# Entering the attention layer: rows spread by TensorE instead of DMA, scores between aggregation tiles, maxima beside products

**Profiler page.** How to read it: one execution, slowest core, us unless ns; L and a number is a source line. 1 busy time by engine, 2 the same in 40 slices (tenths; PEclk the granted TensorE clock), 3 DMA queues, 4 the chain that set the end, 5 groups by cost and what they waited for, 6 DMA issues and landing times.

```text
span 1776.4 us, 14398 instructions
## 1 busy us (share of the span) xinstructions
PE 1511.0 (85%) x5660; PEld 894.3 (50%) x5660; DVE 794.8 (45%) x1139; ACT 392.1 (22%) x589; POOL 298.8 (17%) x303
## 2 busy tenths in 40 slices
PE   6688777786997999979999999999999985955566
PEld 2234444443774447734444444456465464625565
DVE  8163777875673113322111154122122163069997
ACT  1122232322222112211001100100101100119875
POOL 2788788200000001100000011000000021000000
PEclk9899898998998999989999999999999996678999
DMA  8996333333231003370300234510010037220111
GB/s 213 231 319 208 96 91 69 99 93 110 94 132 36 0 1 118 87 164 1 124 0 1 67 97 99 105 55 0 0 54 1 1 106 177 78 78 30 44 44 30
DMA packets 58135, 148.98 MB, mean 84 GB/s; under 512 B 18009, under 2 KB 29611, under 8 KB 57046
## 3 DMA queue, kind: packets, MB, share of 16 engines
q1 hardware_dynamic: 26571, 91.75, 17.5%
q0 software_dynamic: 18480, 46.71, 10.5%
q10 hardware_dynamic: 13000, 9.38, 2.0%
HBM read 118.37 MB, written 26.11 MB: 81 GB/s over the span
## 4 chain that ended last, share of the span: by engine, by line
PE 67%; DVE 15%; DMA 9%; ACT 4%; issue 4%; POOL 0%; SPq 0%; DVEq 0%; ACTq 0%; POOLq 0%
PE ps L755 30%; PE ps L838 11%; PE ps L831 10%; PE ps L844 5%; DMA arena<-in_L_gnn_basis 4%; PE ps L728 3%; DVE arena L1545 2%; PE ps L749 2%; DVE arena L1601 2%; DVE arena L1255 2%; DMA arena<-x_resid 2%; DMA conv_in<-arena 1%; ACT arena L1157 1%; ACT arena L1158 1%; DVE arena L1323 1%
## 5 line engine op out<-in xcount | busy, mean ns | idle before, releaser
L755 PE MATMUL ps<-arena 128*125 128x512 f32 x1360 | 621.0, 608 | 16.5 <-DVE arena L1343 10.2
L755 PEld LDWEIGHTS ps<-arena 128*125 128x125 f32 x1360 | 252.7, 192 | 305.4 <-issue 286.9
L635 POOL DMA_INDIRECT edge_table<-arena x160 | 217.0, 1356 | 84.1 <-issue 83.8
L838 PE MATMUL ps<-z_rel,wide 125*125 125x512 f32 x800 | 190.4, 401 | 13.5 <-DMA gate_w<-in_L_gnn_gate_w 11.4
L838 PEld LDWEIGHTS ps<-z_rel,wide 125*125 125x125 f32 x800 | 151.2, 189 | 53.5 <-DMA gate_w<-in_L_gnn_gate_w 12.2
L831 PE MATMUL ps<-arena 125*125 125x512 f32 x400 | 172.0, 592 | 0.0
L983 PE MATMUL ps<-arena 125*125 125x129 f32 x800 | 106.4, 294 | 63.7 <-DVE arena L1601 59.1
L844 PE MATMUL ps<-z_sage,counts 125*125 125x512 f32 x600 | 141.7, 396 | 12.3 <-DVE arena L1446 7.5
L728 PE MATMUL ps<-arena 128*128 128x512 f32 x240 | 117.4, 642 | 35.4 <-DMA arena<-in_L_gnn_basis 25.3
L1255 DVE SCALAR_TENSOR_TENSOR arena<-arena,att 128x1024 f32<-128x1024 f32 x116 | 142.7, 1278 | 7.3 <-DMA arena<-in_L_gnn_basis 7.1
L1036 ACT ACTIVATE arena<-ps 128x500 f32<-128x500 f32 x80 | 46.4, 588 | 413.1 <-PE ps L749 413.1
(11 more groups left out here) (181 smaller groups left out, 1356.0 us busy)
## 6 DMA issues: line engine op xcount, KB each, us to landing
arena<-in_L_gnn_basis SPq DMA_DIRECT2D x120, 512.0 KB, 5.1
x_resid<-arena POOLq DMA_DIRECT2D x30, 250.0 KB, 2.7
arena<-gat_rows SPq DMA_DIRECT2D x12, 625.0 KB, 5.3
adj_weight<-arena ACTq DMA_DIRECT2D x50, 122.1 KB
counts<-adj_count POOLq DMA_DIRECT2D x1, 6103.5 KB, 35.2
arena<-adj_weight SPq DMA_DIRECT2D x2, 2929.7 KB
arena<-x_resid POOLq DMA_DIRECT2D x20, 250.0 KB, 3.2
arena<-in_L_gnn_W POOLq DMA_DIRECT2D x4, 1024.0 KB, 7.7
```

Of the source, the lines that this page charges most:

```text
L635: pool.indirect_dma_start(table_d, bass.IndirectOffsetOnAxis(slot[:, c:c + 1], 0), rec[:, c, :], None, bounds_check=last_slot, oob_is_err= ...
L755: last = pe.matmul(bank, lhsT=hT_tile(g)[:, k, :], rhs=w(k), start=(k == 0), stop=(k == KT - 1))
L838: last = pe.matmul(bank, lhsT=wide[0:P, g % 2, k, r, :], rhs=z_rel[0:P, k, r, s, :], start=(k == 0 and r == 0 and s == 0), stop=(k == NT - ...
```

**Starting point.**

| | us |
|---|---|
| median of 3 runs | 1780.98 |
| profiled execution | 1778.11, span 1776.4, mean granted clock 0.936 of full speed |
| VectorE starts the last tile of the last aggregation | 1479.86 |
| TensorE: scores of the ten tiles | 1498.46 to 1539.8, granted clock 0.50 |
| of that for each tile: transposes, score rows, score columns | 1.10, 1.84, 1.70 |
| TensorE: GAT products | 1539.8 to 1576 |
| VectorE: maxima of two heads | 1565.83 to 1597 |
| attention, first product with counts | 1605.39 |
| end | 1776.4 |

**Computes.**

```python
h = jnp.maximum(_layernorm(x), 0.0)                # x: residual after the last sage layer
hh = jnp.einsum('hif,ni->hnf', W, h)               # 4 heads x 128
logits = a_src . hh[:, src] + a_dst . hh[:, dst]   # per head and edge
logits = jax.nn.leaky_relu(logits, negative_slope=0.2)
seg_max = jax.ops.segment_max(logits.T, src, num_segments=n)
ex = jnp.exp(logits.T - seg_max[src])
denom = jax.ops.segment_sum(ex, src, num_segments=n)
agg = jax.ops.segment_sum(ex / denom[src] * hh[:, dst], src, num_segments=n)
x = x + agg
```

**Modification.** What it does, in the order of the kernel:

- The weights of GAT that the score weights need are loaded a second time, early, and the score weights are made in the products of the second convolution instead of between tiles of the last aggregation.
- In the last aggregation, TensorE transposes each finished tile and makes its score rows (8 x 125) behind the next tile's aggregation. Score columns are no longer made by a product of their own but by transposing the rows.
- ScalarE turns each tile of the counts in place into 0 where there are edges and 2^100 where there are none, once its aggregation is done. The mask and the sum matrix are no longer stored to or read from DRAM.
- Score rows and head rows of heads 0 and 1 are spread over 128 partitions by TensorE (a product with a broadcast column) and copied from PSUM by ScalarE. Heads 2 and 3 still take their head rows by way of DRAM.
- The maxima of heads 0 to 2 are made beside the GAT products; those of head 3 stand inside the attention, one operation in every second of the first twenty tiles. Before, each of these twenty tiles held one.
- Buffers move, so that all of this is held at once.

```diff
-        mask = arena[0:P, 0:6250].bitcast(BF16).rearrange("p (k n) -> p k n", k=NT)
-        total = arena[0:P, 6256:12506].bitcast(BF16).rearrange("p (k n) -> p k n", k=NT)
...
+        total = sums
+        hh = arena[:, 0:NT * HEADS * (LAT + 1)].rearrange("p (t h f) -> p t h f", t=NT, h=HEADS)
+        ad_rows = nc.alloc_sbuf_tensor_at("ad_rows", [128, HEADS, NODES], F32, offset=arena_at + 4 * 5160)
...
+        top = sb("top", [128, HEADS, NT])
+        far = sb("far", [128, 1])
...
+            if l == GAT:
+                at = 22740 + KT * P * t if t < 7 else 47322 + KT * P * (t - 7)
+                return arena[:, at:at + KT * P].rearrange("p (k c) -> p k c", k=KT)
+            return hT[:, g % 2]
+
+        def z_at(l, q):
+
+            return (3 if l == GAT else 2) + q % 2
...
-            sp.wait_ge(agg_mm, agg_before(GAT))
-            sp.wait_ge(sum_stored, 32)
-            move(mask.rearrange("p k n -> p (k n)"), count_d.rearrange("p m c -> p (m c)"), mask_in)
-            move(total, sum_d, total_ready)
-            sp.wait_ge(score_row, 1)
-            sp.dma_start(rows_d[0], score_rows).then_inc(rows_stored, 16)
-            sp.wait_ge(rows_stored, 16)
-            for h in range(HEADS):
-                sp.dma_start(ad_rows[:, h, :], rows_d[0, h].partition_broadcast(128)).then_inc(adrow_in, 16)
-
             def load_head_rows(h):
 
-                sp.wait_ge(top_row, h + 1)
-                sp.dma_start(rows_d[1].rearrange("(v h) (t c) -> h v t c", v=2, t=NT)[h], top_rows[:, h % 2, :]).then_inc(rows_stored, 16)
-                sp.wait_ge(rows_stored, 16 * (h + 2))
-                if h >= 2:
-                    sp.wait_ge(expd, NT * (h - 1))
+                sp.wait_ge(top_row, h - 1)
+                sp.dma_start(rows_d.rearrange("(v h) (t c) -> h v t c", v=2, t=NT)[h], top_rows[:, h % 2, :]).then_inc(rows_stored, 16)
+                sp.wait_ge(rows_stored, 16 * (h - 1))
+                sp.wait_ge(expd, NT * (h - 1))
                 for v in range(2):
-                    sp.dma_start(head_rows[:, h % 2, v, :], rows_d[1, 4 * v + h].partition_broadcast(128)).then_inc(headrow_in[h % 2], 16)
+                    sp.dma_start(head_rows[h % 2][v], rows_d[4 * v + h].partition_broadcast(128)).then_inc(headrow_in, 16)
 
             def store_head(h):
 
                 sp.wait_ge(head_out, h + 1)
                 move(out.rearrange("(t p) f -> p t f", p=P)[:, :, h * LAT:(h + 1) * LAT], selfs[:, :, h * LAT:(h + 1) * LAT], stored)
 
-            load_head_rows(0)
-            load_head_rows(1)
...
-                if l == SAGE2:
-                    pool.wait_ge(split_done, splits_before(GAT))
+                if l == CONV0:
+                    pool.wait_ge(typed_summed, NT)
+                    for hd in range(HEADS):
+                        pool.dma_start(gat_w[:, :, hd * LAT:(hd + 1) * LAT],
+                                       a["L3_gnn_W"][hd].rearrange("(k p) f -> p k f", p=128)).then_inc(a_in, 16)
...
+            def node_scores(t):
+
+                g = NT * GAT + t
+                if t == 0:
+                    pe.wait_ge(score_w_ready, 4)
+                pe.wait_ge(hT_ready, g + 1)
+                for k in range(KT):
+                    last = pe.matmul(ps[0:8, 2 + t // 4, (t % 4) * P:(t % 4 + 1) * P], lhsT=score_w[:, k, :], rhs=hT_tile(g)[:, k, :],
+                                     start=(k == 0), stop=(k == KT - 1))
+                last.then_inc(score_mm, 1)
...
                 for t in range(NT):
                     aggregate_tile(l, t)
-
-            def node_scores(t):
-
-                g = NT * GAT + t
-                if t == 0:
-                    pe.wait_ge(score_w_ready, 4)
-                    pe.wait_ge(zvec_out, NT * GAT)
-                if t == 4:
-                    pe.wait_ge(agg_out, agg_before(GAT))
-                for k in range(KT):
-                    pe.matmul(ps[0:P, 4, 8 * t:8 * t + 8], lhsT=hT_tile(g)[:, k, :], rhs=score_w[:, k, :],
-                              start=(k == 0), stop=(k == KT - 1))
-                for k in range(KT):
-                    last = pe.matmul(ps[0:8, 5 + t // 4, (t % 4) * P:(t % 4 + 1) * P], lhsT=score_w[:, k, :], rhs=hT_tile(g)[:, k, :],
-                                     start=(k == 0), stop=(k == KT - 1))
-                last.then_inc(score_mm, 1)
-
+                    if l == SAGE2 and t:
+                        transpose_tile(GAT, t - 1)
+                    if l == SAGE2 and t > 1:
+                        node_scores(t - 2)
+
+            transpose_tile(GAT, NT - 1)
+            node_scores(NT - 2)
+            node_scores(NT - 1)
+
+            pe.wait_ge(score_row, 2)
+            for t in range(NT):
+                last = pe.transpose(ps[0:P, 3, 8 * t:8 * t + 8], score_rows[:, t * P:(t + 1) * P], ident[0:8, 0:8])
+            last.then_inc(columns_ready, 1)
+
+            def spread_scores(h):
+
+                if h >= 2:
+                    pe.wait_ge(adrow_ready, h - 1)
+                for c in range(3):
+                    nodes = slice(512 * c, min(512 * c + 512, NODES))
+                    last = pe.matmul(ps[:, 5 * (1 - h % 2) + c, 0:nodes.stop - nodes.start], lhsT=ident[0:8, h:h + 1].broadcast_to([8, 128]),
+                                     rhs=score_rows[:, nodes], start=True, stop=True)
+                last.then_inc(adrow_mm, 1)
+
+            def spread_tops(h):
+
+                pe.wait_ge(top_ready, h + 1)
+                for v in range(2):
+                    pe.wait_ge(adrow_ready, 3 + v)
+                    if h:
+                        pe.wait_ge(headrow_ready, v + 1)
+                    for t in range(NT):
+                        last = pe.matmul(ps[:, 5 * (1 - v) + t // 4, (t % 4) * P:(t % 4 + 1) * P], lhsT=score2[0:P, h, v, t:t + 1].broadcast_to([P, 128]),
+                                         rhs=ident[0:P, 0:P], start=True, stop=True)
+                    last.then_inc(headrow_mm, 1)
+
+            pe.wait_ge(agg_out, agg_before(GAT))
+            pe.wait_ge(hT_ready, NT * (GAT + 1))
+            spread_scores(0)
+            spread_scores(1)
+            pe.wait_ge(score_copied, 1)
             pe.wait_ge(weights_in, 16 * loads_before(GAT + 1))
-            transpose_tile(GAT, 0)
-            for t in range(NT):
-                if t + 1 < NT:
-                    transpose_tile(GAT, t + 1)
-                pe.wait_ge(hT_ready, NT * GAT + t + 1)
-                node_scores(t)
             for t in range(NT):
                 z_product(GAT, t)
+                if t == 1:
+                    spread_scores(2)
+                if t == 3:
+                    spread_scores(3)
+                if t == 6:
+                    spread_tops(0)
+            spread_tops(1)
 
             def transpose_tops(h):
 
@@ -967,11 +1001,11 @@
                              ident[0:P, 0:P]).then_inc(top_transposed, 1)
 
             pe.wait_ge(zact_out, z_before(GAT + 1))
-            transpose_tops(0)
-            transpose_tops(1)
+            pe.wait_ge(headrow_ready, 4)
             pe.wait_ge(gat_in, 1)
             for h in range(HEADS):
-                pe.wait_ge(top_row, max(2, h + 1))
+                if h >= 2:
+                    pe.wait_ge(top_row, h - 1)
...
+            for t in range(NT):
+                std(2 * NT + t)
+                if t:
+                    copy_hT(GAT, t - 1)
+                act.wait_ge(agg_mm, agg_before(SAGE2) + t + 1)
+                act.activation(counts[0:P, t, :], counts[0:P, t, :].bitcast(F32), ACT.Relu, bias=far[0:P, :], scale=-FAR).then_inc(masked, 1)
+            copy_scores(0)
+            copy_hT(GAT, NT - 1)
+            copy_scores(1)
+
+            def copy_ad_row(h):
+
+                act.wait_ge(adrow_mm, h + 1)
+                act.activation(ad_rows[:, h, :], ps[:, 5 * (1 - h % 2):5 * (1 - h % 2) + 3, :].rearrange("p n c -> p (n c)")[:, 0:NODES], ACT.Copy).then_inc(adrow_ready, 1)
+
+            def copy_head_rows(h):
+
+                for v in range(2):
+                    act.wait_ge(headrow_mm, 2 * h + v + 1)
+                    b0 = 5 * (1 - v)
+                    act.activation(head_rows[h][v][:, 0:8 * P].rearrange("p (n c) -> p n c", n=2), ps[:, b0:b0 + 2, 0:4 * P], ACT.Copy)
+                    act.activation(head_rows[h][v][:, 8 * P:NODES], ps[:, b0 + 2, 0:2 * P], ACT.Copy).then_inc(headrow_ready, 1)
+
+            copy_ad_row(0)
+            copy_ad_row(1)
             for t in range(NT):
                 high_part(GAT, t)
+                if t == 1:
+                    copy_ad_row(2)
+                if t == 3:
+                    copy_ad_row(3)
+                if t == 6:
+                    copy_head_rows(0)
+            for n in range(2):
+                act.wait_ge(x_stored[n], 16 * 15)
+            copy_head_rows(1)
 
             def copy_top_rows(h):
-                act.wait_ge(top_transposed, h + 1)
-                if h >= 2:
-                    act.wait_ge(rows_stored, 16 * h)
```

(131 more changed lines are left out.)

**After the run.** The edit saved 3.4% of the run time.

The kernel takes 1721.09 us (median of 4 runs, 1717.39 to 1726.21) against 1781.16 before. The ratio is 0.9656, with a 95% interval of 0.9613 to 0.9700, which is 53 to 69 us.

A forecast was written before the change was run, and what follows sets the result against it. Between the last aggregation and the attention no engine was taken as the limit: they take turns. From 1781 us, 56 for the entry and 10 for the attention's first twenty tiles come off: 1715, 8 times in 10 between 1702 and 1735.

The forecast's parts named there:

- The last tile's end and the start of the maxima: Before the attention: last aggregation tile ends at 1483, about 11 us follow, maxima begin near 1494 instead of 1565.83.
- 56 us for the entry: From last aggregation to attention: first product with counts at 1549 instead of 1605, 56 us saved.
- The third head beside the products: Before the attention: thirty maxima at 1.5 us last until 1541; products, 36.3 us, and spreads end about the same time.
- The attention's first twenty tiles: VectorE's pitch falls from 4.25 to 3.5 us, ScalarE's passes limit at 3.6 to 3.9; about 10 us saved.
- The ways to end slower: Maxima at 3 us each add 60 us; TensorE's clock at 0.50 stretches the aggregation some 15; 1790 us; slower: 0.03.

**Why the prediction was right, and which term was off.**

**The outcome.** The kernel became 60 us faster (1781.16 to 1721.09 us, ratio 0.9656); forecast were 66, with 1715 us and a range of 1702 to 1735, which holds it. What the change shortens is a chain of turns: before it, from the last aggregation tile to the attention, one engine worked while the others waited. The main cause of the 60 us is the shortening of that entry, 125.5 us before (1479.86 to 1605.39) and 76.9 after (1481.40 to 1558.25). Another 14 us come from the attention's first twenty tiles; some 2 us are lost elsewhere, most of them ahead of the entry.

**What the entry's gain is made of.** By positions, 14.0 us went ahead of the last score products, 37.9 from there to the score columns and 21.1 between these and the first maximum; 15.6 came back for the third head's maxima and 8.7 for a longer wait behind them. The largest part is one that the change's name does not mention. In the score stage, the stretch in which TensorE made the attention scores of all ten tiles, a product with only 8 columns made the score columns, between transposes and score rows. While it was in the stream, TensorE's granted clock stayed at 0.50 (1.2 GHz) for all 41.3 us of the score stage. With that product alone dropped from the kernel before, and the columns made by ten small transposes, the clock rose to 0.96 to 1.00 (2.4 GHz) after some 6 us, the stage took 17.0 us, and the kernel took 1743.1 us instead of 1778.5; 30 to 35 us, against the 60 of the whole change, can be had by this alone. The second part is the wait for the residual: with the loads of mask and sum matrix only started later, the kernel before took 1764.3 us instead of 1778.8. By the profile these two edits gave 30.0 and 15.9 us, each alone; together they were not tried. Making the scores between the aggregation tiles is worth 4 us by the profile, and by the medians not clear of the noise: with all of them moved behind the aggregation the changed kernel took 1723.3 us. Spreading the score rows by TensorE instead of DRAM is worth 6 us by the profile and nothing that the medians show (1721.6 us without it): it lets the maxima start 18 us earlier, and 12 of these end in VectorE's wait for TensorE. These parts were measured one at a time, on two different kernels, and need not add up to the whole. What the spreading of the head rows by TensorE and the earlier score weights are worth was not tried.

**The last tile's end and the start of the maxima: right, in part by luck.** The forecast put the last aggregation tile's end at 1483 and the first maximum 11 us behind it, at 1494. VectorE took up the last tile at 1481.40, and from there to the first maximum at 1494.42 it took 13.0 us: two errors of about 2 us cancel. The tile pitch was 6.2 us, as forecast. The forecast halved the times of the slow score stage, so it took a clock of 1.00 for the new place, and between the aggregation tiles it was 1.00. It never asked why the score stage before was slow, and so its 56 us for the entry hold the largest part without naming it.

**The third head beside the products: right in position, off in what ends the entry.** The maxima ended at 1541.3, forecast 1541 (thirty at 1.5 us from 1494 give 1539; they took 46.9 us with the small operations between the heads). The step that failed was that the products, 36.3 us, and the spreads run beside the maxima and end at about the same time; the spreads had no price in it. TensorE had 39.1 us of products, 12.1 of score spreads and 9.3 of spreads of the maxima, without a pause, and ended at 1549.4; ScalarE's copies came behind it. So TensorE ended 8 us after the maxima, and the first product with counts was at 1558.25, not 1549. That term was mis-sized: 47 us saved at this position where 56 were forecast. About 5 of these 9 us are TensorE's clock (an estimate from the numbers that follow), which was at 0.50 from 1493 to 1501: the first twelve spread matmuls took 7.34 us where the next twelve took 4.73, and the first sixteen product matmuls 9.27 where the next sixteen took 7.13. Two runs show that TensorE was the limit: with one head's maxima fewer in the entry, the entry kept its length to 0.1 us, and with half of the products left out the kernel took 1708.4 us, 10 us less by the profile, and VectorE's wait of 11.9 us was gone.

**The attention's first twenty tiles: right, a little small.** Forecast 10 us, measured 14.0 (90.2 to 76.3). With the maxima of two heads put back inside, the twenty tiles took 90.2 us again and the kernel 1734.1 us. ScalarE was busy for 40.00 of the 40 us from 1560 and VectorE for 39.0: both are full now. The forecast gave ScalarE's three passes 3.6 to 3.9 us, up to the sum of their durations. They start 1.23, 1.23 and 1.13 us apart by the profile, each a little before the one ahead of it has ended, and in the first ten tiles they took 3.59 us for each, the fast end of that range. In the total, the 9 us too many for the entry and the 4 too few here cancel in part; that is why 1715 came within 6 us of 1721.

**The ways to end slower: none came.** The maxima with two float32 streams cost 1460 ns each, as before, and TensorE's clock was 1.00 from 1441 to 1479, in the aggregation with the scores between its tiles.

**What to carry to other kernels.**

Where engines take turns, read for each wait what ends it and also at which clock the engine worked that everybody waited for; here a small product on that engine took 17 us itself, and without it the stage was 24 us shorter. Order bulk loads behind the small loads that the path is waiting for. When work is moved beside other work, sum every engine's list in that stretch, with the copies and spreads that the change itself adds; the longest list is the new end, and work on the others is free up to it.

**What the runs showed of the hardware.**

TensorE's row of busy time said 10.00 of 10 us in the slow score stage, and the clock was 0.50 for all of it; with the 8-column product dropped, the same transposes and score rows brought it to 1.00 within 4 to 6 us, after idle times of 8.5 and of 21 us alike. The Trainium skill ("TensorE: Matmul & The Clock Gate", section "What's actually happening") says that the clock is set by how busy TensorE has lately been; by the profile's busy time the trace does not agree, and which property of the instruction stream decided was not tried.

The clock also fell later, at the same point of the program: in the kernel after it was 1.00 until 1491 and 0.50 from 1493 to 1501, and the first twelve spread matmuls took 7.34 us where six later ones took 2.37. There, 2.71 us of idling and ten transposes of 8 columns (1.25 us) stand ahead. The idling is not needed for it: with all scores moved behind the aggregation TensorE worked from 1476 to 1492 at 1.00 but for the first 4 us, was idle for 0.46 us only, made the ten small transposes, and the clock was at 0.50 from 1497 on:

```profile
1492.30 1.25 PE L954 MATMUL ps<-ident,arena 8*125 8x8 f32 x10 [0.46 <-ACT arena L1169]
1493.41 5.58 PE L963 MATMUL ps<-arena,ident 8*128 8x512 f32 x12
1498.92 9.35 PE L753 MATMUL ps<-arena 128*125 128x512 f32 x16
```

Whether the small transposes or the spreads behind them bring the clock down was not tried. Nor does the place of the fall repeat exactly: with the score rows by way of DRAM, the same 2.71 us of idling were followed at once by transposes at the slow pace (1.10 us for a tile, from 1482.81).
